# Two mixtures of experts on one core: gate and up weights packed into full tiles, 64-column tiles in a down product, slot rows loaded by SyncE, and a shorter VectorE loop

## The chip, the cores and the metric

One NeuronCore of a Trainium2 chip runs the kernel. The metric is the device time of one execution in microseconds. All data are 32-bit floats; a matmul of such data stands in the trace as two MATMUL records, each one pass of the moving operand through the array.

## What is computed

Two layers, each an attention followed by a mixture of experts, over 2048 tokens (8 x 256) of width 512. The change is in the two mixtures. The first has 64 experts, 6 choices per token, hidden width 352, at most 384 tokens per expert, and a shared expert of hidden width 704 that every token passes. The second has 8 experts, 2 choices per token, hidden width 512, and clamps its gate and up values.

```python
def _L0_ffn_ref(hidden_states, gate_w, w_gate, w_up, w_down, sh_gate, sh_up, sh_down):
    scores = jax.nn.softmax(x @ gate_w.T, axis=-1)
    topk_w, topk_idx = jax.lax.top_k(scores, TOP_K)          # 6 of 64
    ...
    g = jnp.einsum('ecd,efd->ecf', buf, w_gate)              # f = 352
    u = jnp.einsum('ecd,efd->ecf', buf, w_up)
    eo = jnp.einsum('ecf,edf->ecd', jax.nn.silu(g) * u, w_down)
    gathered = eo[se, pos_c] * (sw * valid.astype(sw.dtype))[:, None]
    y = jnp.zeros_like(x).at[st].add(gathered).reshape(B, S, D)
    return y + _shared_swiglu(hidden_states, sh_gate, sh_up, sh_down)
```

The second mixture takes `gate = min(g, 7)`, `up = clip(u, -7, 7)` and `(up + 1) * gate * sigmoid(1.702 * gate)` before its down product.

## The kernel before

The program is a row of phases, with all engines meeting between them: layer 0's attention, `route_and_share` (router, shared expert, and the scatter of each token's normalised row into its experts' slots in HBM), `experts` (first mixture), layer 1's attention, and `moe1` (second mixture). Each engine runs its own list of instructions, in the order written; semaphores tie the lists together. Nothing is reordered by a planner.

**`route_and_share`, the shared expert.** For each of four blocks of 512 tokens, `up(n, k)` on TensorE (L646 to L653) makes six pairs of products, gate in `pg` and up in `pu`, for hidden rows in pieces of 128, 128, 128, 128, 96 and 96 (`FTS`). ScalarE takes the SiLU of `pg` (L513), VectorE multiplies it with `pu` into `h` (L533), and `down(n)` (L661) multiplies `h` with the down weights, four token tiles with six pieces each.

**`experts`.** TensorE, for each expert e, in this order (L929 on): `up` (gate and up products of e), `transposes` (of the next expert's rows), `down` of e. `up` takes the hidden rows in three pieces `FT0` of 128, 128 and 96: for each piece four matmuls into `pg` (L905) and four into `pu` (L908), each with w moving columns, where w is the number of slots that the expert's load asks for, one of 384, 256, 224 and 192 (`WIDTHS`, chosen by `by_width`). `down` (L920) makes for each slot tile of 128 slots three matmuls of 512 columns; `by_load` takes 2 slot tiles, or 3 where the load is above 256. With a load of up to 192 the second tile has 64 slots or fewer in use.

ScalarE takes the SiLUs (L799), copies the transposed rows to SBUF (L787), and issues the loads of the slot rows `xs` (L804, `reload`: after `meta_ready` and `tp_ready` of the expert before). VectorE multiplies `sg` and `pu` into `h` (L856), waits until all adds of the previous expert have landed (`added`), copies weights and token numbers of the next expert out of `xs` (`take_meta`, L842 and L843), and scales `po` into `eo` (L862). GpSimd adds the rows of `eo` to the result in HBM by indirect DMAs (L762; L765 is a small one that keeps the count of three). SyncE loads the weights (L748 to L751) of expert e+2 when `down` of e is done; weights, rows, `h` and `eo` have two buffers each, `po` has two.

**`moe1`.** Jobs of up to 384 slots of one expert. VectorE's loop over four pieces of the hidden width does per piece: clamp the gate (L2033), clamp the up value from PSUM (`up0`, L2040), clamp it again and add 1 (`up1`, L2043), gate times sigmoid (L2049), and the product `h` (L2052). TensorE's `down` waits for the last `h`; between it and the last up product stand the transposes of the next job.

## Time and profile before

| | |
|---|---|
| median of three runs | 2967.53 us (2965.09 to 2975.5) |
| the profiled execution, its own time | 2970.34 us |
| its span, first to last instruction | 2968.6 us |
| attention, layer 0, and router | 0 to 170 us |
| shared expert beside the scatter | 170 to 430 us |
| first mixture's experts | 430 to 1420 us |
| attention, layer 1 | 1420 to 2402 us |
| second mixture's router and scatter | 2402 to 2516 us |
| second mixture's jobs | 2516 to 2968 us |

The span of the profiled execution is 1.7 us under its own time, and that time is 2.8 us above the median. An engine's busy share is a mean over these stages; a stage is read by its own windows and by who waits for whom in it. In a timeline row, the number in brackets is how long the engine sat idle before the row, and what ended that.

### The profile page before, as it was taken

To read this page: it belongs to the slowest core of one execution; us is meant where nothing else is said; L and a number is where in the kernel's file an instruction comes from. 1 tells how busy PE (TensorE), PEld (TensorE's weight loads), DVE (VectorE), ACT (ScalarE), POOL (GpSimd) and SP (SyncE) were. 2 spreads that over 40 slices of the span, in tenths; PEclk is the share of its full clock that TensorE was granted. 3 is DMA by queue.
4 is the path that set the end of the run, shared out by engine and by line. 5 is a ranking of instruction groups with operands and counts; after the bars stand their busy time and mean duration, and the time that the engine had idled before them with its cause. 6 is when DMAs were issued, how large, how long until landed. Compare 5 with 4: busy or idle time off the path is not lost. (4 is left out here: it accounts for less than half of the span.)

```text
span 2968.6 us, 52348 instructions
## 1 busy us (share of the span) xinstructions
PE 2705.6 (91%) x15206; PEld 1854.9 (62%) x15207; DVE 1281.7 (43%) x3888; ACT 1039.5 (35%) x3134; POOL 1151.7 (39%) x1594
## 2 busy tenths in 40 slices
PE   7899979999999999998598998999999865999997
PEld 3454437777777767775476676766766552555654
DVE  6541111211111111111377878878778733343433
ACT  1120001111111111111387877777788810112221
POOL 1125702332322222222366756757757614111111
PEclk9999989999999999999799999999999955999999
DMA  6597626777777767775824516426335007354552
GB/s 252 208 418 302 253 94 191 233 237 223 239 217 223 234 186 223 223 224 141 234 61 115 136 48 140 109 64 150 78 77 143 2 2 289 95 151 144 167 164 76
DMA packets 211068, 502.26 MB, mean 169 GB/s; under 512 B 28568, under 2 KB 71832, under 8 KB 200656
## 3 DMA queue, kind: packets, MB, share of 16 engines
q1 hardware_dynamic: 153744, 361.44, 38.1%
q0 software_dynamic: 37312, 81.40, 11.8%
q10 hardware_dynamic: 19840, 57.32, 5.6%
q8 instruction: 84, 1.38, 0.2%
q14 instruction: 88, 0.72, 0.1%
HBM read 318.96 MB, written 184.52 MB: 170 GB/s over the span
## 5 line engine op out<-in xcount | busy, mean ns | idle before, releaser
L1175 POOL TENSOR_SCALAR q_prob<-q_prob,q_norm 128x256 f32<-128x256 f32 x1024 | 493.4, 500 | 311.9 <-DVE q_norm L1409 311.9
L762 POOL DMA_INDIRECT rows_added<-e_eo,e_back x129 | 200.5, 1554 | 728.1 <-DVE e_eo L862 688.9
L920 PE MATMUL e_po<-e_wd,e_h 128*128 128x512 f32 (+1 forms) x774 | 343.5, 593 | 1.2 <-issue 0.7
L368 PE MATMUL q_tps<-g_ident,q_prob 128*128 128x128 f32 x2048 | 279.4, 280 | 59.3 <-POOL q_prob L1175 57.9
L799 ACT ACTIVATE e_sg<-e_pg 128x192 f32<-128x192 f32 (+6 forms) x192 | 66.4, 347 | 714.1 <-PE e_pg L905 511.6
L905 PE MATMUL e_pg<-e_xt,e_wg 128*128 128x224 f32 (+6 forms) x1536 | 312.3, 347 | 4.5 <-DVE e_h L856 3.7
L908 PE MATMUL e_pu<-e_xt,e_wu 128*128 128x224 f32 (+6 forms) x1536 | 310.2, 345 | 0.0
L368 PEld LDWEIGHTS q_tps<-g_ident,q_prob 128*128 128x128 f32 x2048 | 221.1, 142 | 126.5 <-POOL q_prob L1175 106.6
L905 PEld LDWEIGHTS e_pg<-e_xt,e_wg 128*128 128x128 f32 (+1 forms) x1536 | 268.2, 182 | 48.6 <-issue 32.9
L1300 ACT ACTIVATE q_prob<-q_masked,q_ntop 128x256 f32<-128x256 f32 x512 | 256.3, 502 | 106.6 <-DVE q_ntop L1407 105.6
L908 PEld LDWEIGHTS e_pu<-e_xt,e_wu 128*128 128x128 f32 (+1 forms) x1536 | 267.0, 182 | 13.9 <-issue 1.3
L1394 DVE CUSTOM_DVE_ANT_0 q_masked<-q_score,q_mask 128x256 f32<-128x256 f32 x512 | 196.0, 420 | 179.1 <-PE q_score L1547 150.6
L856 DVE TENSOR_TENSOR e_h<-e_sg,e_pu 128x192 f32<-128x192 f32 (+6 forms) x192 | 72.0, 376 | 404.5 <-PE e_pu L908 379.3
L920 PEld LDWEIGHTS e_po<-e_wd,e_h 128*128 128x128 f32 (+1 forms) x774 | 142.0, 190 | 156.8 <-issue 155.8
L1300 ACT ACTIVATE q_prob<-q_score,q_ntop 128x256 f32<-128x256 f32 x512 | 232.2, 457 | 0.0
L1956 POOL DMA_INDIRECT out<-x_eo,x_token x45 | 69.5, 1544 | 387.1 <-DVE x_eo L2064 312.7
L1292 ACT ACTIVATE q_probt<-q_tps 128x512 f32<-128x512 f32 x256 | 152.3, 595 | 78.2 <-PE q_tps L368 76.0
L1417 DVE COPY q_probt<-q_tps 128x512 f32<-128x512 f32 x256 | 174.7, 682 | 4.2 <-PE q_tps L368 4.0
L1396 DVE TENSOR_REDUCE q_top<-q_score 128x2 f32<-128x512 f32 x256 | 175.4, 685 | 0.0
L1547 PE MATMUL q_score<-q_ks,q_qs 64*128 64x512 f32 x512 | 131.0, 509 | 24.3 <-ACT q_prob L1300 12.3
L1577 PE MATMUL q_ot<-q_probt,q_vv 128*32 128x128 f32 x4096 | 144.1, 284 | 0.0
L2105 PE MATMUL x_po<-x_wd,x_h 128*128 128x512 f32 x296 | 132.5, 603 | 11.8 <-DVE x_h L2052 8.1
(248 smaller groups left out, 3968.9 us busy)
## 6 DMA issues: line engine op xcount, KB each, us to landing
e_wg<-in_w_gate SPq DMA_DIRECT2D x64, 704.0 KB, 4.5
e_wu<-in_w_up SPq DMA_DIRECT2D x64, 704.0 KB, 6.4
expert_slots<-z_zero SPq DMA_DIRECT2D x32, 1160.0 KB
e_xs<-expert_slots ACTq DMA_DIRECT2D x63, 580.0 KB, 7.1
e_wd<-in_w_down SPq DMA_DIRECT2D x128, 256.0 KB, 8.0
q_ks<-split SPq DMA_DIRECT2D x128, 256.0 KB, 5.7
x_wgu<-in_gate_up SPq DMA_DIRECT2D x15, 2048.0 KB, 8.4
split<-q_high SPq DMA_DIRECT2D x80, 256.0 KB, 2.6
```

Of the source, the lines that this page charges most:

```text
L368: mm = pe.transpose(psum[:, c * P:(c + 1) * P], src[:, c * P:(c + 1) * P], t.ident[:, :])
L762: pool.indirect_dma_start(out=d["y"], out_offset=bass.IndirectOffsetOnAxis(ap=back[p][:, s:s + 1], axis=0), in_=eo[p][:, s, :], in_offset= ...
L905: mm = pe.matmul(pg[q][0:m, 0:w], wg[p][:, c, f:f + m], xt[p][:, c, 0:w], start=(c == 0), stop=(c == DC - 1))
L908: mm = pe.matmul(pu[q][0:m, 0:w], wu[p][:, c, f:f + m], xt[p][:, c, 0:w], start=(c == 0), stop=(c == DC - 1))
L920: mm = pe.matmul(po[(CT * p + s) % 2][:, :], h[p][0:m, k, s * P:(s + 1) * P], wd[p][0:m, k, :], start=(k == 0), stop=(k == NF - 1))
L1175: pool.tensor_scalar(half, half, norm[(b * NU + u) % NN][:, k:k + 1], 1.0, ALU.mult, ALU.mult).then_inc(prob_ready, 1)
L1292: act.activation(probt[v // 2 % 2][:, 2 * pr + 1, :, :], tps[:, 1, :].rearrange("p (n q) -> p n q", q=P), ACT.Copy).then_inc(probt1_ready, 1)
L1300: act.activation(prob[(b * NU + i) % NP][:, k % 2, (k // 2) * S:(k // 2 + 1) * S], src, ACT.Exp, bias=ntop[i % 2][:, k:k + 1], accum_out=t ...
L1394: step.later(dve.tensor_tensor_reduce(out=masked[:, i % 2, k, :], in0=score[i % 2][:, k, 0:S], in1=mask[:, s, :], scale=1.0, scalar=FMIN, ...
L1396: step.later(dve.reduce_max(top[:, 2:4], score[i % 2][:, :, S:2 * S], axis=AX.X))
L1417: dve.tensor_copy(probt[v // 2 % 2][:, 2 * pr, :, :], tps[:, 0, :].rearrange("p (n q) -> p n q", q=P)).then_inc(probt0_ready, 1)
L1577: mm = pe.matmul(ot[32 * c:32 * c + 32, s * P:(s + 1) * P], vv[:, n, 4 * g2 + c, par * HD:par * HD + 2 * HD], probt[j % 2][:, c, n, :], st ...
```

## The change

- **Packed gate and up.** In the shared expert, gate and up weights lie side by side: five pairs of full pieces, and then one tile of 64 gate and 64 up columns. In `experts` there are 704 columns: first the mixed tile (64 gate, 64 up), then 32 gate and 32 up columns, then two pairs of 128. The 32+32 columns are multiplied as two 64-column tiles of the array, one with the left half of the slots, one with the right half. ScalarE and VectorE move the parts to where they meet (64 partitions of `sg`, and `narrow`).
- **64-column tiles in the down product.** For a load of up to 192 (`halved`) the second slot tile is made as two 64-column tiles, one for each half of the 512 output columns; the result, the scaling and the add have 256 columns, with two half rows per token.
- **Slot rows by SyncE.** `xs` is loaded by SyncE behind the weights, in four DMAs per expert instead of one by ScalarE.
- **`moe1`.** 1 is added to the up bias once; `up1` is gone, its maximum is taken in the instruction that makes `h`. The piece loop has two widths, 384 and 128.

```diff
-WIDTHS = (CAP, 2 * P, 2 * P - 32, 2 * P - 64)
+WIDTHS = (CAP, 2 * P, 2 * P - 32, P + HALF)
...
@@ route_and_share
             def up(n, k):
-                for w, psum, done in ((wg, pg, gate_done), (wu, pu, up_done)):
+                for g, psum, done in ((0, pg, gate_done), (1, pu, up_done))[:2 if k < FTS else 1]:
+                    f = (2 * k + g) * P
                     for c in range(DC):
-                        mm = pe.matmul(psum[k % 2][0:m, :], w[:, c, f:f + m], t.xt[:, c, ds(n * NTOK, NTOK)], start=(c == 0), stop=(c == DC - 1))
+                        mm = pe.matmul(psum[k % 2][:, :], wgu[:, c, f:f + P], t.xt[:, c, ds(n * NTOK, NTOK)], start=(c == 0), stop=(c == DC - 1))
                     mm.then_inc(done, 1)
...
-                    for k, (f, m) in enumerate(FTS):
-                        mm = pe.matmul(po[s % 2][:, :], h[0:m, k, s * P:(s + 1) * P], wd[0:m, k, :], start=(k == 0), stop=(k == NF - 1))
+                    for k in range(NF):
+                        r = slice(0 if k < FTS else FH, P)
+                        mm = pe.matmul(po[s % 2][:, :], h[r, k, s * P:(s + 1) * P], wd[r, k, :], start=(k == 0), stop=(k == NF - 1))
...
@@ experts: SyncE
+            def load_weights(e, p):
+                sp.dma_start(wgu[p][:, :, :], d["w_gate_up"][ds(e, 1), :, :, :].rearrange("o p c f -> (o p) c f")).then_inc(weights_in[p], 16)
+                sp.dma_start(wd[p][FQ:P, 0, :], d["w_down"][ds(e, 1), 0:FQ + FH, :].rearrange("o f d -> (o f) d")).then_inc(weights_in[p], 16)
+                for k in range(1, NF):
...
+                    sp.dma_start(xs[p][0:HALF, 1, :], rows(P, HALF)).then_inc(xs_in[p], 16)
+                    sp.dma_start(xs[p][HALF:P, 1, :], rows(P if halved else P + HALF, HALF)).then_inc(xs_in[p], 16)
...
+            def next_weights(e, p):
+                sp.wait_ge(out_done, CT * (e + 1))
+                load_weights(e, p)
+            def next_rows(e, p):
+                sp.wait_ge(tp_ready, CT * (e - 1))
+                sp.sem_inc(rows_used, 1)
+                sp.wait_ge(meta_ready, 4 * (e - 1))
...
+            with sp.Fori(1, E0 // 2 - 1) as j:
                 for p in range(2):
+                    next_weights(2 * j + p, p)
+                    next_rows(2 * j + p + 1, 1 - p)
...
@@ experts: ScalarE
+                        act.activation(sg[q][FH:P, 0:w], pg[q][0:FH, 0:w], ACT.Silu).then_inc(silu_ready, 1)
+                        act.wait_ge(up_done, u + 1)
+                        for n in range(2):
+                            at = FH * n + FQ
+                            act.activation(narrow[p][at:at + FQ, 0:w // 2], pu[q][FH * n:FH * n + FQ, 0:w // 2], ACT.Silu).then_inc(silu_ready, 1)
...
-                act.wait_ge(meta_ready, 2 * (e + 1))
-                act.wait_ge(tp_ready, CT * (e + 1))
-                load_rows(e + 2, p)
...
@@ experts: TensorE
-                        pe.wait_ge(h_ready, u + 1)
+                        pe.wait_ge(h_ready, HN * e + H0[k])
...
+                            for c in range(DC):
+                                for n in range(2):
+                                    mm = pe.matmul(pu[q][FH * n:FH * (n + 1), 0:w // 2], wgu[p][:, c, f + P:f + P + FH],
+                                                   xt[p][:, c, w // 2 * n:w // 2 * (n + 1)], start=(c == 0), stop=(c == DC - 1))
...
+                            if s == 1 and halved:
+                                for c in range(2):
+                                    mm = pe.matmul(po[(CT * p + s) % 2][HALF * c:HALF * (c + 1), 0:DH], h[p][:, k, P:P + HALF],
+                                                   wd[p][:, k, DH * c:DH * (c + 1)], start=(k == 0), stop=(k == NF - 1))
+                                continue
...
@@ moe1: VectorE
-                    dve.tensor_scalar(up1[k % 2][:, 0:w], up0[k % 2][:, 0:w], -LIMIT, 1.0, ALU.max, ALU.add).then_inc(up1_ready, 1)
...
-                    dve.tensor_tensor(h[p][:, k, 0:w], gate[k % 2][:, 0:w], up1[k % 2][:, 0:w], ALU.mult).then_inc(h_ready, 1)
-                    dve.wait_ge(h_ready, u + 1)
+                    dve.scalar_tensor_tensor(out=h[p][:, k, 0:w], in0=up[k % 2][:, 0:w], scalar=1.0 - LIMIT, in1=gate[k % 2][:, 0:w],
+                                             op0=ALU.max, op1=ALU.mult).then_inc(h_ready, 1)
```

`H0 = (1, 2, 5)` and `HN = 5`: VectorE counts `h_ready` five times per expert (64 rows, twice 32 rows, two full pieces). So TensorE's third piece waits until all three parts of the mixed piece are in `h`.

**Order on TensorE, `up` at the narrowest width (192 slots).** The first fence is the kernel before, the second the changed one; `e_pg` and `e_pu` are the PSUM tiles, "x4" is four matmuls in a row.

```order
L903 ISA
L905 MATMUL e_pg<-e_xt,e_wg 128x192 x4
L908 MATMUL e_pu<-e_xt,e_wu 128x192 x4
L903 REGISTER_ALU
L905 MATMUL e_pg<-e_xt,e_wg 128x192 x4
L908 MATMUL e_pu<-e_xt,e_wu 128x192 x4
L903 REGISTER_ALU
L905 MATMUL e_pg<-e_xt,e_wg 96x192 x4
L908 MATMUL e_pu<-e_xt,e_wu 96x192 x4
```

```order
L961 ISA
L963 MATMUL e_pg<-e_xt,e_wgu 128x192 x4
L972 MATMUL e_pu<-e_xt,e_wgu 64x96 x8
L961 REGISTER_ALU
L963 MATMUL e_pg<-e_xt,e_wgu 128x192 x4
L967 MATMUL e_pu<-e_xt,e_wgu 128x192 x4
L961 REGISTER_ALU
L963 MATMUL e_pg<-e_xt,e_wgu 128x192 x4
L967 MATMUL e_pu<-e_xt,e_wgu 128x192 x4
```

Six runs of four matmuls of 192 columns have become five, and eight matmuls of 64 weight columns and 96 moving columns. The mixed piece, which has the longest way to `h`, stands first.

**Order on TensorE, `down` for a load of up to 192.** First the kernel before (its two-tile branch), then the halved branch of the changed one.

```order
L915 ISA
L918 ISA
L920 MATMUL e_po<-e_wd,e_h 128x512 x3
L918 REGISTER_ALU
L920 MATMUL e_po<-e_wd,e_h 128x512 x3
```

```order
L980 ISA
L983 ISA
L993 MATMUL e_po<-e_wd,e_h 128x512
L986 REGISTER_ALU
L993 MATMUL e_po<-e_wd,e_h 128x512
L986 REGISTER_ALU
L993 MATMUL e_po<-e_wd,e_h 128x512
L983 REGISTER_ALU
L990 MATMUL e_po<-e_wd,e_h 64x256 x6
```

The second slot tile's three matmuls of 512 columns are six of 64 weight columns and 256 moving columns, in three pairs; in the first tile a wait stands between the pieces.

**Order on SyncE in `experts`.** First the body of the loop before, where one expert's weights follow another's; then the changed one ahead of its loop, weights of one expert and rows of the next but one, an order that its loop repeats.

```order
L748 ISA
L748 DMA e_wg<-in_w_gate 128x1408
L749 DMA e_wu<-in_w_up 128x1408
L751 DMA e_wd<-in_w_down 128x512
L751 ISA
L751 DMA e_wd<-in_w_down 128x512
L751 ISA
L751 DMA e_wd<-in_w_down 96x512
```

```order
L756 DMA e_wgu<-in_w_gate_up 128x2816
L757 DMA e_wd<-in_w_down 96x512
L759 DMA e_wd<-in_w_down 128x512 x2
L725 TENSOR_LOAD m_load
L725 ISA x2
L726 COMPARE_AND_BRANCH
L766 DMA e_xs<-expert_slots 64x580
L767 DMA e_xs<-expert_slots 64x580
L769 DMA e_xs<-expert_slots 128x580
L770 DMA e_xs<-expert_slots 128x580
```

The rows have moved from ScalarE's queue to a place behind the weights in SyncE's.

## Rows read from the trace of the kernel before

**Rows 1.** The page, part 1: busy time of each engine, its share, instructions

```profile
PE 2705.6 (91%) x15206; PEld 1854.9 (62%) x15207; DVE 1281.7 (43%) x3888; ACT 1039.5 (35%) x3134; POOL 1151.7 (39%) x1594
```

**Rows 2.** Windows: PE, PEld, DVE, ACT, POOL busy (x), granted clock, DMA share, GB/s

```profile
170.00:430.00 260.00, 252.08 (x586) 107.47 (x586) 53.91 (x140) 20.48 (x29) 95.33 (x99) 1.00 0.62 250
...
430.00:1420.00 990.00, 951.09 (x4362) 732.83 (x4362) 184.64 (x459) 137.32 (x322) 284.30 (x194) 0.98 0.74 218
...
2516.00:2968.00 452.00, 415.83 (x1436) 246.03 (x1436) 173.30 (x382) 90.54 (x134) 69.50 (x45) 0.98 0.43 134
```

**Rows 3.** Waits, first mixture: who waited for what, us in total, times, longest

```profile
PE e_pg L905 <- DVE e_h L856: 3.7, 2, 2.9
...
DVE e_eo L862 <- DVE e_back L843: 38.5, 45, 0.9
```

**Rows 4.** Timeline of TensorE, one first-mixture expert: start, duration, line, tile, count

```profile
566.15 1.46 PE L905 MATMUL e_pg<-e_xt,e_wg 128*96 128x192 f32 x8
...
568.75 1.04 PE L368 MATMUL e_tp<-g_ident,e_xs 128*128 128x128 f32 x8
...
569.62 5.32 PE L920 MATMUL e_po<-e_wd,e_h 128*128 128x512 f32 x12
...
574.78 1.68 PE L905 MATMUL e_pg<-e_xt,e_wg 128*128 128x224 f32 x8
```

**Rows 5.** Groups by shape: SiLUs of 128 gate rows, two per expert

```profile
L799 ACT ACTIVATE e_sg<-e_pg 128x192 f32<-128x192 f32 x62 | 20.2, 330 | 256.2 <-PE e_pg L905 144.3 <-issue 111.6
...
L799 ACT ACTIVATE e_sg<-e_pg 128x224 f32<-128x224 f32 x52 | 18.6, 357 | 225.8 <-PE e_pg L905 142.6 <-issue 83.1
...
L799 ACT ACTIVATE e_sg<-e_pg 128x256 f32<-128x256 f32 x12 | 4.6, 383 | 55.9 <-PE e_pg L905 48.5 <-issue 7.4
```

**Rows 6.** Timeline of TensorE in the attention: 32-column tiles and their neighbours

```profile
1703.03 1.08 PE L1577 MATMUL q_ot<-q_probt,q_vv 128*32 128x128 f32 x32
...
1704.04 0.50 PE L1547 MATMUL q_score<-q_ks,q_qs 64*128 64x512 f32 x2
...
1709.54 1.89 PE L1464 MATMUL q_out<-q_wv,q_xt 128*128 128x256 f32 x8
...
1711.37 0.86 PE L1577 MATMUL q_ot<-q_probt,q_vv 128*32 128x128 f32 x24
```

**Rows 7.** Timeline of TensorE in the router: 64 moving columns, 128x128 weights

```profile
156.96 1.00 PE L629 MATMUL r_pu<-r_gate_wt,r_xts 128*128 128x64 f32 x8
...
157.80 0.61 PE L368 MATMUL r_pg<-g_ident,r_xns 128*128 128x128 f32 x4
```

**Rows 8.** Timeline, first mixture: VectorE and GpSimd around one add

```profile
575.74 1.41 DVE L862 TENSOR_SCALAR e_eo<-e_po,e_weight 128x512 f32<-128x512 f32 x2 [0.84 <-PE e_po L920]
...
578.01 0.39 DVE L856 TENSOR_TENSOR e_h<-e_sg,e_pu 128x224 f32<-128x224 f32 x1 [0.86 <-PE e_pu L908]
...
578.03 1.56 POOL L762 DMA_INDIRECT rows_added<-e_eo,e_back  x1 [9.58 <-DVE e_eo L862]
...
588.77 0.17 DVE L842 COPY e_weight<-e_xs 128x2 f32 x1 [4.32 <-issue]
...
589.88 1.41 DVE L862 TENSOR_SCALAR e_eo<-e_po,e_weight 128x512 f32<-128x512 f32 x2 [0.88 <-DVE e_back L843]
```

**Rows 9.** DMA queues, 560 to 1400 us: packets, MB, share of 16 engines

```profile
q1 hardware_dynamic: 37840, 118.97, 40.4%
...
q0 software_dynamic: 18048, 31.47, 21.4%
```

**Rows 10.** Timeline of the shared expert: its last SiLU, and the wait before down

```profile
337.20 0.59 ACT L513 ACTIVATE r_sg<-r_pg 96x512 f32<-96x512 f32 x1 [6.27 <-PE r_pg L652]
...
341.46 4.99 PE L661 MATMUL r_po<-r_wd,r_h 128*128 128x512 f32 x11 [0.86 <-DVE r_h L533]
```

**Rows 11.** Second mixture: VectorE's second clamp; waits of TensorE there

```profile
2577.85 0.36 DVE L2043 TENSOR_SCALAR x_up<-x_up 128x384 f32<-128x384 f32 x1
...
PE x_po L2105 <- DVE x_h L2052: 8.1, 11, 1.7
```

More of the change, by code:

```diff
@@ L31 @@
 ZA = 2 * B
-FT0 = [(f, min(P, F0 - f)) for f in range(0, F0, P)]
+FT0 = (F0 + P - 1) // P
+FH, FQ = 64, 32
 FS = 704
-FTS = [(0, P), (P, P), (2 * P, P), (3 * P, P), (4 * P, 96), (4 * P + 96, 96)]
+FTS = FS // P
 NTOK = 512
@@ L690, in experts @@
         ph = Phase(nc, ctx, "e_")
-        NF = len(FT0)
-        wg = [ph.sb(f"wg{p}", [P, DC, F0]) for p in range(2)]
-        wu = [ph.sb(f"wu{p}", [P, DC, F0]) for p in range(2)]
+        NF = FT0
+        NW = 4
+        HN, H0, HS = NF + 2, (1, 2, 5), (1, 4, 5)
+        wgu = [ph.sb(f"wgu{p}", [P, DC, 2 * F0]) for p in range(2)]
         wd = [ph.sb(f"wd{p}", [P, NF, D]) for p in range(2)]
@@ L705, in experts @@
         po = [ph.ps(f"po{p}", [P, D]) for p in range(2)]
+        narrow = [ph.sb(f"narrow{p}", [P, CAP // 2]) for p in range(2)]
         weights_in = [ph.sem(f"weights_in{p}") for p in range(2)]
         xs_in = [ph.sem(f"xs_in{p}") for p in range(2)]
-        adding, added, meta_ready = ph.sems("adding added meta_ready")
+        adding, added, meta_ready, rows_used = ph.sems("adding added meta_ready rows_used")
         tp_ready, xt_ready, gate_done, up_done, silu_ready, h_cleared, h_ready, out_done, eo_ready = ph.sems(
@@ new lines, in load_rows, with rows, body @@
+            def load_rows(e, p):
+                def rows(at, n):
+                    return d["slots"][ds(e * CAP + at, n), :]
+                def body(n, halved):
+                    sp.dma_start(xs[p][0:HALF, 1, :], rows(P, HALF)).then_inc(xs_in[p], 16)
+                    sp.dma_start(xs[p][HALF:P, 1, :], rows(P if halved else P + HALF, HALF)).then_inc(xs_in[p], 16)
+                    if n == CT:
+                        sp.dma_start(xs[p][:, 0, :], rows(0, P)).then_inc(xs_in[p], 16)
+                        sp.dma_start(xs[p][:, 2, :], rows(2 * P, P)).then_inc(xs_in[p], 16)
+                    else:
+                        sp.dma_start(xs[p][0:HALF, 0, :], rows(0, HALF)).then_inc(xs_in[p], 16)
+                        sp.dma_start(xs[p][HALF:P, 0, :], rows(HALF, HALF)).then_inc(xs_in[p], 16)
+                by_load(sp, e, body)
@@ L758, in body @@
                     pool.wait_ge(eo_ready, 2 + CT * (e + 1))
-                    pool.wait_ge(meta_ready, 2 * (e + 1))
+                    pool.wait_ge(meta_ready, 4 * (e + 1))
                     pool.sem_inc(adding, 1)
                     for s in range(n):
+                        if s == 1 and halved:
+                            pool.indirect_dma_start(out=half_rows, out_offset=bass.IndirectOffsetOnAxis(ap=back[p][:, s:s + 1], axis=0),
+                                                    in_=eo[p][:, s, 0:DH], in_offset=None, compute_op=ALU.add).then_inc(added, 16)
+                            continue
@@ L836, in _, with body @@
                 dve.memset(h[p][:, :, :], 0.0).then_inc(h_cleared, 1)
[L837 removed]
+                dve.memset(wd[p][0:FQ, 0, :], 0.0).then_inc(h_cleared, 1)
+            dve.wait_ge(h_cleared, 4)
             def take_meta(j, e, p):
[L840 to L841 removed]
+                def body(n, halved):
+                    dve.wait_ge(xs_in[p], 64 * (j + 1))
                     dve.tensor_copy(weight[p][:, 0:n], xs[p][:, 0:n, ds(e + WCOL, 1)].rearrange("p s o -> p (s o)")).then_inc(meta_ready, 1)
[L843 removed]
+                    if not halved:
+                        dve.tensor_tensor(back[p][:, 0:n], xs[p][:, 0:n, IDCOL], t.spare_row[:, 0:n], ALU.max).then_inc(meta_ready, 3)
+                        return
+                    dve.tensor_tensor(back[p][:, 0:1], xs[p][:, 0:1, IDCOL], t.spare_row[:, 0:1], ALU.max).then_inc(meta_ready, 1)
+                    for k in range(2):
+                        at = slice(HALF * k, HALF * (k + 1))
+                        dve.tensor_tensor(back[p][at, 1:2], xs[p][at, 1:2, IDCOL + 1 + k], t.spare_row[at, CT:CT + 1], ALU.max).then_inc(meta_ready, 1)
                 by_load(dve, e, body)
@@ L2027, in one_job, with hidden @@
                 dve.wait_ge(meta_ready, 2 * (job + 1))
-                by_load(dve, job, lambda m: hidden_and_out(job, j, p, e, m * P, m))
-            def hidden_and_out(job, j, p, e, w, m):
+                load = dve.value_load(t.job_load[0:1, ds(job, 1)], min_val=0, max_val=T)
+                with dve.If(load > P):
+                    hidden(job, p, e, JC)
+                with dve.Else():
+                    hidden(job, p, e, P)
+                by_load(dve, job, lambda m: weigh(job, p, m))
+            def hidden(job, p, e, w):
                 def clamp_gate(k):
```

191 lines of the change are left out of this document (103 added, 88 removed).

## The prediction

> **What bounds the kernel now.** I read the page's busy shares first, then windows, then who waits for whom, then single timelines. TensorE is busy 2705.6 of 2968.6 us, no other engine over 43% [rows 1]. The windows say where that holds: 252 of 260 us in the shared expert, 951 of 990 us in the first mixture, 416 of 452 us in the second mixture's jobs, all at a granted clock of 0.98 or more, so at the 2.4 GHz level [rows 2]. In the first mixture TensorE's waits for the engines that feed it are almost nothing: 3.7 us for `h` [rows 3]. There a microsecond taken from TensorE is a microsecond of the kernel, as long as nothing else is nearly as long per expert. One thing is: VectorE's `eo` waits 45 times for the step ahead of it (`e_back`), which itself waits for the adds of the expert before [rows 3]. I come back to it.
>
> **One expert now.** At 192 slots a run of four matmuls (8 passes) takes 1.30 us: two of them from 566.15 to 568.75. The transposes take 0.87 us, `down` 5.16 us for 12 passes of 512 columns, 0.43 us each [rows 4]. So 6 x 1.30 + 0.87 + 5.16 = 13.8 us per expert at 192; runs scale with columns, 1.52 us at 224, 1.73 at 256, 2.60 at 384 (proportion). How many experts of each: two full-piece SiLUs per expert, so 62 is 31 experts at 192, 52 is 26 at 224, 12 is 6 at 256 [rows 5]; of 64 one is left, at 384. The 31 are just those that take the halved branch, as its limit is 192 too.
>
> **Do two 64-column tiles run at once?** No 64-column tile is in this trace; the nearest row is the attention's, of 32 columns. There 32 passes of 128 moving columns take 1.01 us to the next start [rows 6]. One after the other they would take four times as many rounds: the transposes' pass of 128 columns costs 0.87/8 = 0.109 us [rows 4], 32 of them 3.5 us, 8 rounds of four 0.87. So the tiles do run side by side, at no loss but 0.14 us for the block. A change of tile shape has a price of its own: `q_out`'s 8 passes of 256 columns take 1.83 us up to the 32-column tiles, against 1.73 by proportion [rows 6], so 0.1 us a change. I take 0.19 us for in and out. A rule of the Trainium skill speaks against the full factor: "TensorE: Matmul & The Clock Gate", section "Measured speedup vs the span model", gives 2.38x for three column tiles of 512. By it a pair would gain a factor of about 1.6 and not 2, an estimate from that page, and the sum below would lose some 17 us. I go by the row.
>
> A second bound is the loading of weights: passes of only 64 moving columns with 128 weight columns follow each other at 0.84/8 = 0.105 us [rows 7], where the columns alone would need half of the transposes' 0.109. So a pair of tiles with 96 moving columns costs between 0.081 us (columns) and 0.105 us (weights) per round.
>
> **Packed gate and up, first mixture.** Six runs become five and a half-run of 8 rounds. Half-run: 0.65 to 0.84 us at 192, 0.76 to 0.84 at 224, 0.87 at 256, 1.30 at 384. Saved, less 0.19 for two changes of shape: 0.46 (or 0.27) x 31, 0.57 (or 0.49) x 26, 0.67 x 6, 1.1 x 1 = 14.3 + 14.8 + 4.0 + 1.1 = 34 us, or 8.4 + 12.7 + 4.0 + 1.1 = 26. I take 30. The extra small steps on ScalarE (two narrow SiLUs) and VectorE (two narrow products) lie beside TensorE's two pieces of 128, 2.6 us long.
>
> **Halved second down tile.** Six passes of 512 (2.58 us) become 6 rounds of 256 (1.29 us): 1.29 - 0.19 = 1.10 us, times 31 = 34 us.
>
> **Shared expert.** Four blocks lose one gate run or up run of 8 passes of 512 each: 4 x 8 x 0.43 = 13.8 us. Given back: the last tile has no up product behind which its SiLU can hide. Now TensorE waits 0.86 us for `h`, after an up run; the SiLU takes 0.59 us [rows 10] and a hand-over of some 0.17 us, so each wait grows by 0.76, four times 3.0 us. And the last down piece has 64 rows of the array instead of 96: if that is a tile shape of its own, as the score's is [rows 6], 16 times 0.19 = 3.0 us. Left: 7.8 us (10.8 without the last). The scatter by GpSimd in the same stage is busy 95 of 260 us [rows 2] and is not in the way.
>
> **Second mixture.** The clamp that is removed stands between the last up product and `h`: it starts at 2577.85 and takes 0.36 us, some 0.39 with its hand-over. TensorE waited 11 times for that `h`, 8.1 us in all [rows 11], and at most 0.39 of each wait can go: 4.3 us. I add 0.7 for other waits, 5 us in all; the new product with two operations is bounded by the removed one's price from below (no dearer) and by 0.2 us more per job from above (15 jobs, 3 us). Jobs of two tiles now clamp 384 instead of 256 columns; TensorE's 3.4 us per piece there covers that.
>
> **The loop that comes next.** `eo` of expert e ends at 575.74 + 1.41 = 577.15; GpSimd starts its adds 0.88 us later; at 588.77 they have landed and VectorE copies the next numbers; the next `eo` ends at 591.29 [rows 8]. Counted from the end of `down` (574.78 [rows 4]), the next `eo` ends 16.5 us later, whatever TensorE does. With a period of 13.8 us that is 2.7 us after its own `down`; with the new period of a 192 expert, 13.8 - 0.37 - 1.10 = 12.35 us, it would be 4.15. Who waits for that: VectorE must then make the three parts of the mixed piece, about 0.86 + 0.8 us later (the row at 578.01 starts 0.86 after `eo` [rows 8]), and TensorE's third piece needs them at 1.30 + 0.75 + 0.19 + 2.60 = 4.8 us after `down`. So 3.1 us of lateness are free and 1 us would be a stall. In the 16.5, `eo` now has 256 columns for its second tile (-0.35) and two small copies come on top (+0.3), so 1.0 us stays over. What may shorten the rest: the second add of a halved expert moves half the bytes, and the adds share the 16 DMA engines with the weights (61.8% of their time for the two queues [rows 9]) and no longer with the rows at the same time, which now come behind the weights. No row has that price; I bound it by 0 and 1 us and, as both effects point one way, take 0.7. Left is a stall of 0.3 us, x 31 = 9 us lost; the ends are 31 us and 0.
>
> The weights themselves go out when `down` ends, ahead of the rows in one queue now, so they can only come earlier. SyncE waits for `meta_ready` before the rows; what is queued behind that wait is the next expert's weights, due a period later, and the wait ends with the adds, 14.0 us after the `down` before (574.78 to 588.77), about 1.6 us into a period of 12.35: no harm. The move of the rows also frees ScalarE from that same wait. I cost it at nothing; if the SiLUs' cover were gone, it would be a stall of the size above.
>
> **Sum.** 30 + 34 + 7.8 + 5 - 9 = 68 us. The profiled execution took 2970.3 us; 2970.3 - 68 = 2902, and the median shown is 2.8 us below the profiled one: 2899.
>
> **Rivals.**
> 1. *The adds bound the first mixture.* For it: 45 of the waits are already of that kind. Nothing shortens the loop, and the stall is 31 us: total gain 46, time 2922. Against it: the rows leave the adds' company.
> 2. *Tiles overlap only in part*: each pair waits for its weights or for its partner, a factor of 1.6 instead of 2. Down: 2.58/1.6 = 1.61 instead of 1.29, x 31 = 10 us; half-runs 0.81 at 192 and 0.95 at 224 instead of my middle 0.75 and 0.80: 2 + 4 us, and 1 for the wide ones: 17 less, 2916. For it: no 64-column tile was seen. Against it: the 8 rounds of 32-column tiles.
> 3. *Tiles of 64 columns do not overlap, and each small pass has the floor of 0.105 us.* Then up has 16 passes of 0.105 = 1.68 us for a run of 1.30: -0.57 x 31 (with 0.19) and -0.36 x 26, -0.2 x 6; down -0.19 x 31: -25 - 6 = -31 us, plus 12.8 of the other stages: 18 us slower, 2986. It decides as soon as pairs take over 0.16 us per round at 192. Against it stand the 32 passes in 1.01 us.
> 4. *More than I say*: no stall, no change of shape for 64 rows, loads hidden: 34 + 34 + 10.8 + 5 = 84, time 2884.
>
> **Chances.** My forecast (2888 to 2912) 0.52, rival 1 0.22, rival 2 0.10, rival 4 or beyond 0.10, rival 3 0.03, and 0.03 for something within 9 us of now (0.3%, about what a measurement of this kernel tells from no change), a stall at every expert that eats it all. The range reaches from rival 4 to a little over rival 1: 2880 to 2930. Faster 0.94, same 0.03, slower 0.03.
>
> **What would show it.** In the profile after: `e_po` of 64 columns starting in pairs a few ns apart, 6 rounds in about 1.3 us; the half-run in 0.65 to 0.84 us; a period of 12.3 to 12.7 us for 192 experts; TensorE's waits for `h` before down in the shared expert at 1.6 us; `x_po`'s waits at about 0.25 us. Wrong if TensorE waits tens of us for `e_h` in the first mixture (rival 1, with `e_back` ahead of `e_eo`), or if pairs start a full pass apart (rival 3).

## The result

The changed kernel takes 2944.38 us (median of 5 runs, 2939.42 to 2946.14) against 2965.09 us before (5 runs, 2962.37 to 2975.5): a ratio of 0.9923, 95% interval 0.991 to 0.9937. It is 21 us faster where I had forecast 66, and outside the range of 2880 to 2930.

The two profiled executions differ by 24.2 us (2968.6 and 2944.4). A stage is cut here at the first start of a tile that is new in it, and its length compared:

| stretch | before | after | saved |
|---|---|---|---|
| start to the end of the first mixture's first `down` | 457.9 | 457.9 | 0.0 |
| from there to the end of its 64th `down` | 938.0 | 921.5 | 16.5 |
| to the first `q_out` | 24.6 | 23.3 | 1.3 |
| attention and second router's start (same code), to the first `w_tp` | 981.5 | 976.9 | 4.6 |
| to the first `x_pu` (same code) | 123.1 | 123.2 | -0.1 |
| from there to the end | 443.5 | 441.7 | 1.8 |

The 4.6 us of the attention are no effect of the change: an execution of the kernel before with one wait moved in another stage (e7 below) has 977.0 there, and the executions of the experiments on the changed kernel 972.6 to 980.0. So the length of this one stage tells nothing under some 5 us, and of the 24.2 us some 19 are the change's.

The first stretch holds the shared expert, which did get 5.0 us shorter, and gives nothing. Its start came 4.3 us later (169.93 and 174.20): 1.1 us in the stage ahead, 3.1 in the router, whose clock stayed at 0.50, the lower level, for longer. Windows of 150 to 160 us, before and after:

```profile
150.00:160.00 10.00, 10.00 (x69) 10.00 (x68) 2.82 (x5) 4.46 (x12) 5.90 (x11) 0.71 1.04 398
```

```profile
150.00:160.00 10.00, 10.00 (x51) 10.00 (x50) 2.37 (x5) 3.48 (x9) 4.68 (x8) 0.50 0.99 368
```

Later executions of the same code have 0.50, 0.68 and 1.00 there, so I don't put this down to the change. And behind the shared expert TensorE waits longer for its first data: 10.7 us for slot rows and 5.8 for `e_wd`, where it had 13.6 and 0.85, so 2.1 us more in all.

The page after, part 1, in the columns of [rows 1]:

```profile
PE 2655.9 (90%) x15872; PEld 1807.3 (61%) x15873; DVE 1297.7 (44%) x4021; ACT 1071.8 (36%) x3262; POOL 1151.6 (39%) x1594
```

TensorE lost 49.7 us of busy time, twice what the kernel gained. Work did go; the time didn't follow it. The windows of the shared expert, the first mixture and the second mixture's jobs, in the columns of [rows 2]:

```profile
174.20:424.30 250.10, 244.41 (x554) 102.21 (x554) 53.39 (x139) 20.49 (x29) 95.38 (x99) 1.00 0.63 254
442.80:1379.30 936.50, 907.47 (x5052) 689.56 (x5052) 210.15 (x634) 168.03 (x447) 278.98 (x189) 0.98 0.76 219
2502.70:2944.40 441.70, 408.20 (x1417) 240.61 (x1415) 155.68 (x319) 87.46 (x130) 69.51 (x45) 0.98 0.43 134
```

Where it stayed away is told by the waits in the first mixture, after, against [rows 3]:

```profile
PE e_pg L963 <- DVE e_h L911: 25.6, 11, 9.6
PE e_pg L963 <- DMA e_wd<-in_w_down: 5.8, 1, 5.8
...
DVE e_weight L884 <- issue: 335.3, 61, 15.0
...
DVE e_eo L920 <- DVE e_back L891: 14.9, 20, 0.8
```

TensorE's wait for `h` went from 3.7 to 25.6 us. VectorE's wait is now in front of `e_weight`, the first thing it does behind its wait for the adds.

**TensorE's own work: the pairs run side by side, the changes of shape cost more than forecast.** The timeline of one halved expert of 192 slots, with nothing waited for; compare [rows 4]:

```profile
561.78 1.46 PE L963 MATMUL e_pg<-e_xt,e_wgu 128*128 128x192 f32 x8
563.17 0.88 PE L972 MATMUL e_pu<-e_xt,e_wgu 128*64 128x96 f32 x16
563.98 1.57 PE L963 MATMUL e_pg<-e_xt,e_wgu 128*128 128x192 f32 x8
565.38 1.46 PE L967 MATMUL e_pu<-e_xt,e_wgu 128*128 128x192 f32 x8
...
570.16 2.74 PE L993 MATMUL e_po<-e_wd,e_h 128*128 128x512 f32 x6
572.83 1.52 PE L990 MATMUL e_po<-e_wd,e_h 128*64 128x256 f32 x12
574.27 0.46 PE L963 MATMUL e_pg<-e_xt,e_wgu 128*128 128x224 f32 x1
```

Read start to start. The half-run takes 0.81 us (563.17 to 563.98) where a run takes 1.30; the run in front of it takes 1.39 and the one behind it 1.40. That is 3.60 us for the three. In the single records of the trace the two matmuls of a pair start 7 to 8 ns apart, and a pair follows the pair before it by 0.083 us (the same half-run in e2 below). The columns alone need 0.081, half of a pass of the run (1.30/8), so the eight rounds are 0.66 us of the 0.81, at full overlap. What is left, 3.60 - 2.60 - 0.66 = 0.34 us, is the price of going into the other tile shape and out of it: the first start in the new shape is 0.10 us late and the second 0.05, and on the way back both are 0.10 late.

The halved tile takes 1.44 us (572.83 to 574.27) where half of `down` took 2.58. Its rounds follow each other by 0.216 us, half of a full pass of 0.43, so six are 1.30 us, and in and out cost 0.34 us again: 0.09 ahead of the tile, 0.15 in it, 0.10 behind it. A period is cut at the end of `down`, so the two delays of the way back, 0.19 us, fall in the next expert's. In e5 below, where TensorE never waits for `h`, the run behind a halved tile takes 1.50 us (597.66 to 599.16), and 1.39 behind a whole one (585.16 to 586.55):

```profile
596.21 1.52 PE L988 MATMUL e_po<-e_wd,e_h 128*64 128x256 f32 x12
597.66 1.57 PE L961 MATMUL e_pg<-e_xt,e_wgu 128*128 128x192 f32 x8
599.16 0.88 PE L970 MATMUL e_pu<-e_xt,e_wgu 128*64 128x96 f32 x16
```

The whole period, from the end of one `down` to the next, is 12.41 us for a 192 expert that waits for nothing; it was 13.83. For 224 it went from 15.11 to 14.71, for 256 from 16.39 to 16.08, for the one of 384 from 24.20 to 23.35. The period of an expert behind a halved one is 0.19 longer, 12.60 at 192 and 14.90 at 224 (e1 and e5); the 16.08 and 23.35 stand behind halved ones and contain it. Over the 63 periods from the first to the last `down` (30 of 192, 26 of 224, 6 of 256, 1 of 384; 25 of the 192 and 224 ones behind a halved one) this gives 30 x 1.42 + 26 x 0.40 + 6 x 0.31 + 0.85 - 25 x 0.19 = 51.0 us. Only 16.5 of them arrived; 34.5 us were lost again:

- *Expert 1* has 20.4 us where it had 16.4 (and should have 16.1): 4.3 lost.
- *Three late adds*, at experts 29, 44 and 56: periods of 19.04, 25.07 and 22.16 us where 14.71, 12.60 and 12.41 are undisturbed. The kernel before had lost 0, 4.6 and 1.0 us there. So 4.3 + 7.9 + 8.7 = 21 us more. This is one execution: e4, whose code is the same from expert 2 on, lost 6 us less at these three.
- The rest, some 9 us, in experts next to a halved one: after a period of 12.41 comes one of up to 15.9 that should be 12.60 or 14.90.

The late adds deserve a look. GpSimd's timeline around the first of them, after and before (start, duration, and in brackets the idle time ahead of it):

```profile
844.58 1.56 POOL L816 DMA_INDIRECT rows_added<-e_eo,e_back  x1 [9.39 <-DVE e_eo L920]
852.56 1.55 POOL L816 DMA_INDIRECT rows_added<-e_eo,e_back  x1 [6.43 <-issue]
854.42 1.31 POOL L819 DMA_INDIRECT rows_added<-e_eo,g_spare_to  x1 [0.30 <-issue]
864.01 1.56 POOL L816 DMA_INDIRECT rows_added<-e_eo,e_back  x1 [8.28 <-DVE e_eo L920]
```

```profile
853.61 1.56 POOL L762 DMA_INDIRECT rows_added<-e_eo,e_back  x1 [10.02 <-DVE e_eo L862]
861.96 1.55 POOL L762 DMA_INDIRECT rows_added<-e_eo,e_back  x1 [6.80 <-issue]
863.81 1.31 POOL L765 DMA_INDIRECT rows_added<-e_eo,g_spare_to  x1 [0.30 <-issue]
871.61 1.56 POOL L762 DMA_INDIRECT rows_added<-e_eo,e_back  x1 [6.48 <-DVE e_eo L862]
```

Normally the second add of an expert follows the first by 1.86 us. Here it is issued 8 us behind it. The first add landed at 852.11, and the second starts 0.45 us later, at 852.56. Three adds are held in this way, and they are the same in both kernels: counted from 0, numbers 82, 128 and 163 of 192, in experts 27, 42 and 54. In all ten traces of this case, three held adds in each, the held add starts 0.39 or 0.45 us behind the landing of the one before it. The number doesn't move with the bytes either, as the halved experts' adds carry fewer of them. Before, the slack of a 15.1 us period swallowed the first of them; its row stood in the trace of before, and I had not looked for it. What follows on VectorE and TensorE, after:

```profile
860.45 0.17 DVE L884 COPY e_weight<-e_xs 128x2 f32 x1 [9.88 <-issue]
860.52 0.15 DVE L886 TENSOR_TENSOR e_back<-e_xs,g_spare_row 128x2 uint32<-128x2 f32 x1
861.72 1.41 DVE L920 TENSOR_SCALAR e_eo<-e_po,e_weight 128x512 f32<-128x512 f32 x2 [1.04 <-issue]
863.44 0.39 DVE L907 TENSOR_TENSOR e_h<-e_sg,e_pg 64x224 f32<-64x224 f32 x1 [0.31 <-issue]
```

```profile
864.49 1.86 PE L963 MATMUL e_pg<-e_xt,e_wgu 128*128 128x224 f32 x4 [2.67 <-DVE e_h L911]
...
1094.19 2.29 PE L963 MATMUL e_pg<-e_xt,e_wgu 128*128 128x192 f32 x6 [9.62 <-DVE e_h L911]
```

The adds land at 859.2 (VectorE's wait ends there). Only then come the numbers, then `eo`, whose `down` had ended at 856.0, then GpSimd's next add at 864.01, 4.8 us behind the landing, and then `h`, for which TensorE waits.

### The profile page after: what moved, and what is told of

Same layout as the page of the kernel before. It is cut to its first block and busy times, and to the rows that moved or that the text cites. A ratio compares the mean times of both kernels' runs of the same rounds, so it can differ in the third digit from the quotient of the medians.

```text
span 2944.4 us, 55280 instructions
## 1 busy us (share of the span) xinstructions
PE 2655.9 (90%) x15872; PEld 1807.3 (61%) x15873; DVE 1297.7 (44%) x4021; ACT 1071.8 (36%) x3262; POOL 1151.6 (39%) x1594
## 5 line engine op out<-in xcount | busy, mean ns | idle before, releaser
L816 POOL DMA_INDIRECT rows_added<-e_eo,e_back x98 | 152.4, 1555 | 700.9 <-DVE e_eo L918 359.0
L963 PE MATMUL e_pg<-e_xt,e_wgu 128*128 128x192 f32 (+3 forms) x1536 | 326.7, 356 | 31.5 <-DVE e_h L911 25.6
L963 PEld LDWEIGHTS e_pg<-e_xt,e_wgu 128*128 128x128 f32 x1536 | 270.8, 193 | 79.1 <-issue 34.3
L993 PE MATMUL e_po<-e_wd,e_h 128*128 128x512 f32 x588 | 265.4, 597 | 1.5 <-issue 1.5
L967 PE MATMUL e_pu<-e_xt,e_wgu 128*128 128x192 f32 (+3 forms) x1024 | 208.2, 347 | 0.0
L967 PEld LDWEIGHTS e_pu<-e_xt,e_wgu 128*128 128x128 f32 x1024 | 184.6, 192 | 4.6
L993 PEld LDWEIGHTS e_po<-e_wd,e_h 128*128 128x128 f32 x588 | 107.3, 191 | 113.9 <-issue 113.6
L905 DVE TENSOR_TENSOR e_h<-e_sg,e_pu 128x192 f32<-128x192 f32 (+3 forms) x128 | 48.3, 377 | 251.5 <-PE e_pu L967 250.9
L856 ACT ACTIVATE e_sg<-e_pg 64x192 f32<-64x192 f32 (+3 forms) x64 | 21.8, 341 | 366.2 <-PE e_pg L963 366.2
L1620 PE MATMUL q_score<-q_ks,q_qs 64*128 64x512 f32 x512 | 130.1, 505 | 24.6 <-ACT q_prob L1373 12.6
L2066 ACT ACTIVATE x_sig<-x_gate 128x384 f32<-128x384 f32 (+2 forms) x60 | 28.0, 466 | 320.8 <-DVE x_gate L2112 320.8
```

What stands on the lines that cost most here:

```text
L816: pool.indirect_dma_start(out=d["y"], out_offset=bass.IndirectOffsetOnAxis(ap=back[p][:, s:s + 1], axis=0), in_=eo[p][:, s, :], in_offset= ...
L963: mm = pe.matmul(pg[q][:, 0:w], wgu[p][:, c, f:f + P], xt[p][:, c, 0:w], start=(c == 0), stop=(c == DC - 1))
L967: mm = pe.matmul(pu[q][:, 0:w], wgu[p][:, c, f + P:f + 2 * P], xt[p][:, c, 0:w], start=(c == 0), stop=(c == DC - 1))
L993: mm = pe.matmul(po[(CT * p + s) % 2][:, :], h[p][:, k, s * P:(s + 1) * P], wd[p][:, k, :], start=(k == 0), stop=(k == NF - 1))
```

## The experiments

All take the changed kernel and edit it, unless they say otherwise. "Total" is the time from the end of the first `down` of the first mixture to the end of the 64th, in the profiled execution; it leaves the disturbances of other stages out.

| run | median us | ratio to before (95%) | total us | 192 period |
|---|---|---|---|---|
| before | 2965.09 | 1 | 938.0 | 13.83 |
| after | 2944.38 | 0.9923 (0.991 to 0.9937) | 921.5 | 12.41 |
| e1_swap | 2918.83 | 0.9844 (0.9829 to 0.986) | 898.5 | 12.41 |
| e2_nohalf | 2948.76 | 0.9949 (0.9934 to 0.9964) | 925.1 | 13.53 |
| e3_nohalf_swap | 2945.61 | 0.9932 (0.9916 to 0.9947) | 919.8 | 13.53 |
| e4_rows_act | 2944.19 | 0.9934 (0.9918 to 0.9951) | 913.8 | 12.41 |
| e5_late | 2916.32 | 0.9822 (0.9804 to 0.9839) | 890.2 | 12.41 |
| e6_late_rows | 2919.11 | 0.9832 (0.9816 to 0.9848) | 892.5 | 12.41 |
| e7_before_swap | 2980.2 | 1.0038 (1.0023 to 1.0053) | 951.8 | 13.83 |
| e8_spare64 | 2952.61 (1 run) | | 930.9 | 12.41 |

**e1_swap: `eo` ahead of the wait for the adds.**

```diff
                 by_width(dve, e, hidden)
+                by_load(dve, e, body)
                 if not first:
                     dve.wait_ge(added, 16 * CT * e)
                 if not last:
                     take_meta(j + p, e + 1, 1 - p)
-                by_load(dve, e, body)
```

> Only the place of one wait moves: in the first mixture VectorE writes eo of expert e first, and waits for the adds of the expert before and takes the slot numbers of the next expert only behind it. Theory A (the adds are the new bound): after the change 64 experts should save 56.6 us by their undisturbed periods (31 x 1.43, 25 x 0.40, the rest 1.9) and saved 16.6; 20 of the 40 lost sit in three places where the adds of an expert are issued 8 us apart, some 15 in experts that follow a halved one, 4.4 at expert 1. With eo out of the loop the adds of e start 1.5 us behind the landing of those before in place of 4.8, the loop falls below the 12.41 us period, the 15 us come back and of the 20 more than half: 2914 us (2908 to 2924), and the undisturbed periods stay 12.4 and 14.7. Rival B (transfers bound: the weights and slot rows fill the queue, and the adds land late for that): the same landing times behind down, gain under 8 us, 2938 to 2946. Rival C (the narrow tiles themselves cost more than their rows): no change at all.

Measured 2918.83 us, inside theory A's 2908 to 2924, with nothing but the place of one wait changed. The undisturbed periods stayed at 12.41 and 14.71. Waits, first mixture:

```profile
PE e_pg L962 <- DVE e_h L911: 8.7, 2, 7.9
PE e_pg L962 <- DMA e_wd<-in_w_down: 5.8, 1, 5.8
...
DVE e_weight L884 <- issue: 64.6, 63, 9.5
```

TensorE's waits for `h` fall from 25.6 us in 11 to 8.7 in 2, VectorE's for the adds from 335 to 65 us. The periods behind halved experts are 12.60 and 14.90 throughout. That of expert 29 is undisturbed again, that of 56 is 1.4 us over, and that of 44 is still 11 us over, as three full adds of expert 42 go ahead of it. Rivals B and C both forbade such a gain.

**e2_nohalf and e3_nohalf_swap: no halved tile, without and with the swap.**

```diff
             with eng.Else():
-                with eng.If(load > P + HALF):
-                    body(CT - 1, False)
-                with eng.Else():
-                    body(CT - 1, True)
+                body(CT - 1, False)
```

> The changed kernel with the halved second down tile switched off in all 31 experts of up to 192 rows; all else stays. Theory A: TensorE gives up 31 x 1.03 = 32 us of work, but its periods become 13.4 and more, the adds fit in again, and what was lost behind halved experts (15 us) and most of the 20 us at the three late adds returns: 2940 to 2948 us, level with the changed kernel, so the halved tile as it stands brings nothing. Rival B (transfers bound): the same answer, as a period of 13.4 us also gives them room. Rival C (the packed gate and up, not the halved tile, is what under-delivered, the halved one brings its 32 us): 2968 to 2978 us, slower than both.

> Both edits of the two runs before: no halved tile, and eo ahead of the wait for the adds. Theory A: nothing but expert 1 and the slow adds is lost, so 2965 - 26 (packed, first mixture) - 5 (shared) - 6 (second mixture) + 4 (expert 1) + 1 to 4 = 2934 to 2938 us, 20 us or more above e1_swap, which is the halved tile's own worth. Rival C: the packed part is worth less than 26 us and this stays above 2942.

e2 took 2948.76 us, 4.4 above the changed kernel, and its total is 3.6 us longer. The halved tile takes 1.12 us from its own period (13.53 to 12.41) and gives 0.19 to the next, so 31 x 0.93 = 28.8 us of work in all, and it brought about 4. With the swap under both, e3 against e1, it brings 26.8 us by the medians and 21.3 by the totals. The saving was there all along, and the loop of the adds took it. Here is the same expert shape without the halved tile, TensorE's timeline, with the same 0.81 us for the half-run (604.09 to 604.90):

```profile
602.69 1.46 PE L960 MATMUL e_pg<-e_xt,e_wgu 128*128 128x192 f32 x8
604.09 0.88 PE L969 MATMUL e_pu<-e_xt,e_wgu 128*64 128x96 f32 x16
604.90 1.57 PE L960 MATMUL e_pg<-e_xt,e_wgu 128*128 128x192 f32 x8
606.30 1.46 PE L964 MATMUL e_pu<-e_xt,e_wgu 128*128 128x192 f32 x8
```

e3 missed its expectation: 2945.61 for 2934 to 2938. Its periods say why. Packed gate and up bring 0.30 us at 192 (13.83 to 13.53), 0.40 at 224, 0.51 at 256 (16.39 to 15.88) and 1.05 at 384 (24.20 to 23.15), in all 31 x 0.30 + 26 x 0.40 + 6 x 0.51 + 1.05 = 23.8 us for 64 experts, not 26. Two places stay long besides, expert 44 by 9.6 us where the kernel before had 4.6, and expert 1 by 2.

**e4_rows_act: slot rows of the first two experts by ScalarE.** The first lines are SyncE's, the last two ScalarE's, ahead of its first copy; `row_loader[0]` is the same `load_rows` with ScalarE as the issuing engine.

```diff
-            load_rows(0, 0)
             load_weights(0, 0)
-            load_rows(1, 1)
             load_weights(1, 1)
...
+            row_loader[0](0, 0, act)
+            row_loader[0](1, 1, act)
```

> The changed kernel with the slot rows of experts 0 and 1 alone issued by ScalarE, as in the kernel before, so that the first weights stand at the head of SyncE's queue. Theory A: the wait for e_wd before the first expert (5.80 us) goes back to about 1, and with expert 1's wait 4 to 6 us come back: 2938 to 2941 us. Rival: the first weights land no earlier, because both queues share the same engines; under 1.5 us.

The time is 2944.19 us: nothing. The period of expert 1 did fall to 18.4 us, but the rows, now beside the weights, come later: from the last matmul of the shared expert to the first `down`'s end it is 41.5 us instead of 34.2. The router of this execution ended 10 us early, but e6, with the same edit and no such start, has 40.2 us there against 33.9 in e5. The rival was right in its effect, if not in its words: rows and weights now move at the same time, and what one gains the other gives.

**e5_late and e6_late_rows: the numbers taken one expert later.**

```diff
                 by_width(dve, e, hidden)
-                if not first:
-                    dve.wait_ge(added, 16 * CT * e)
-                if not last:
-                    take_meta(j + p, e + 1, 1 - p)
+                if late:
+                    dve.wait_ge(added, 16 * CT * (e - 1))
+                    dve.sem_inc(adds_seen, 1)
+                take_meta(j, e, p)
                 by_load(dve, e, body)
```

> One step further than e1_swap, and the rest as in the changed kernel: VectorE takes the slot numbers of expert e not one expert ahead but just before it writes eo of e, and there waits only for the adds of e - 2, whose buffer it reuses. Adds that land late then hold no part of h, up to about a whole period late. Theory A (the adds loop is all that was lost beside expert 1): the wait behind the slow adds, 8.7 us at expert 44 in e1_swap, and the small ones behind halved experts go; only expert 1 stays 4 us long, so the first mixture takes 880 to 886 us from the first down to the last (921.5 in the changed kernel, 898.5 in e1_swap), and the time is 2898 to 2908 us. Rival B (transfers bound): slot rows now start later in SyncE's queue and meet the weights; the periods of 12.41 us stretch to 12.8 or more, and the time stays at 2915 or goes above it.

> e5_late with the slot rows of experts 0 and 1 issued by ScalarE as well (the edit of e4_rows_act). In e4 the period of expert 1 fell from 20.4 to 18.4 us. Theory: 2 to 4 us below e5_late by the trace, between the last down of the shared expert and the second expert of the first mixture, which the timing can only just tell. Rival: nothing.

In e5 the waits of TensorE for `h` are gone altogether, though GpSimd still held the same three adds. Waits, first mixture:

```profile
PE e_pg L961 <- DMA e_wd<-in_w_down: 8.1, 6, 5.3
PE e_po L991 <- issue: 3.2, 3, 1.6
PE e_tp L370 <- issue: 1.6, 1, 1.6
PE e_tp L370 <- ACT e_xt L841: 0.3, 1, 0.3
```

Expert 44 is at 12.6 us, 56 undisturbed. The total is 890.2 us, 8.3 below e1 and 31.3 below the changed kernel, though 4 above what I expected; the next thing to be late are the weights, 2.8 us in five waits beside expert 1's 5.3. The time itself missed its range, 2916.32 for 2898 to 2908, and lies where rival B put it. But rival B's mechanism is out: the periods are 12.40 and not 12.8. By the medians e5 is only 2.5 us below e1, within what the runs scatter. In its profiled execution the attention took 980.0 us against e1's 975.1, in the same code; whether that is chance was not tried. e5, e6 and e1 are the three fastest versions, 1.8, 1.7 and 1.6% below the kernel before. e6 missed its 2 to 4 us below e5 and is 2.8 us above it. It shows e4's answer once more: expert 1 falls to 18.0 us and the first `down` ends later. Its expert 46 was 6.2 us over besides, for which the trace names nothing.

**e7_before_swap: e1's edit in the kernel before.**

> The kernel before with only the edit of e1_swap. Theory A: before the change only 7.1 us of the first mixture were above its undisturbed periods, 5.2 of them at experts 41 and 44, so the same edit that was worth 25 us behind the change is worth 1 to 4 here: 2961 to 2965 us. Rival (the edit is good by itself, whatever the tiles): 2945 or less.

Both theories fell. The kernel gets slower, by 0.38%, and its total by 13.8 us: eleven 192 periods are 0.75 us longer, expert 44's 2.0 and 56's 1.9. ScalarE's timeline around one of them, and the same place in the kernel before:

```profile
536.02 0.39 ACTq L804 DMA_DIRECT2D e_xs<-expert_slots  x1
538.11 0.55 ACT L799 ACTIVATE e_sg<-e_pg 128x192 f32<-128x192 f32 x2 [9.33 <-PE e_pg L904]
```

```profile
533.70 0.42 ACTq L804 DMA_DIRECT2D e_xs<-expert_slots  x1
535.81 0.62 ACT L799 ACTIVATE e_sg<-e_pg 128x192 f32<-128x192 f32 x2 [8.11 <-issue]
```

`down` ended at 533.24 and 532.16. In the kernel before, ScalarE issues the slot rows itself, and waits for `meta_ready` before it does. The swap moves the taking of the numbers behind `eo`, so the rows go out 2.8 us behind `down` instead of 1.5, and the first SiLU, which is queued behind them, starts at +4.9 instead of +3.7. TensorE's third piece waits for it, by its waits in the first mixture of e7:

```profile
PE e_pg L904 <- DVE e_h L856: 12.9, 13, 4.7
```

By this reading the part of the change that I costed at nothing, the slot rows moved to SyncE, is what makes a late `meta_ready` harmless, and so what makes e1 possible. No run has the rows alone moved, so that is argued from the two timelines. What the move was worth in the changed kernel itself was not tried either: with the halved tile the numbers come later than before, so I would expect undoing it to cost.

**e8_spare64: 64 spare rows instead of 16 in each add that stands for an unused tile** (their sums go to rows that nobody reads).

> The changed kernel, but the add of spare rows that stands for each unused third add moves 64 rows in place of 16 (their sums go to rows that nobody reads). In every run so far, before and after the change, GpSimd issued the adds numbered 82, 128 and 163 about 8 us behind their predecessors, at whatever time these came. If the issue is held by a count of moved rows, 48 rows more for each expert move these places to lower numbers and there are more of them; if by a count of adds or by the other instructions, they stay at 82, 128 and 163. The time itself is expected above the changed kernel, 2950 to 2990 us, as the adds take longer.

The held adds moved. GpSimd's timeline at the first and third:

```profile
791.58 1.56 POOL L816 DMA_INDIRECT rows_added<-e_eo,e_back  x1 [8.75 <-DVE e_eo L918]
793.44 1.56 POOL L813 DMA_INDIRECT rows_added<-e_eo,e_back  x1 [0.30 <-issue]
799.55 1.43 POOL L819 DMA_INDIRECT rows_added<-e_eo,g_spare_to  x1 [4.55 <-issue]
...
1159.78 1.56 POOL L816 DMA_INDIRECT rows_added<-e_eo,e_back  x1 [9.39 <-DVE e_eo L918]
1167.00 1.55 POOL L813 DMA_INDIRECT rows_added<-e_eo,e_back  x1 [5.66 <-issue]
```

They are now numbers 71 (expert 23) and 142 (expert 47) where they were 82 (expert 27) and 163 (expert 54); 128, the third full add of the expert with 384 slots, stayed. In rows moved up to the hold: 27 x 272 + 128 = 7472 in the other kernels, 23 x 320 + 256 = 7616 here; and 14,928 and 15,232 for the later one. So they go roughly by the number of moved rows, about every 7,500, and not by the number of adds. Rows alone are not the whole count: here 7616 had gone out without a hold, and the other kernels held the add that would have made 7600. What else counts was not tried. Long periods followed here too, at experts 25 and 49 (8.5 and 6.9 us over), and those of 29 and 56 were undisturbed again or nearly (14.71 and 12.63). That the count of three full adds in a row is what holds number 128 fits, but no run varied it.

## Why the prediction failed, step by step

- **What bounds the kernel.** Right: TensorE, as long as nothing else was nearly as long per expert. I named the thing that was, and sized it too small.
- **Two 64-column tiles run at once.** Right: a round takes 0.216 us at 256 columns where a full pass of 512 takes 0.43. Rivals 2 and 3 are out. The half-run's 0.81 us is rival 2's figure, but 0.15 of it are changes of shape and its rounds are at the lower bound. (Rival 3's own terms for `up` add up to 28 us and not 25; it changes nothing.)
- **A change of tile shape: the second step that failed.** I took 0.19 us for in and out; it measured 0.34 around column tiles. [rows 6] had it: besides the 0.1 us ahead of the 32-column tiles, their 32 passes took 0.14 longer than the columns needed. I saw that, booked it as a loss "for the block" and left it out of the sum. Halved tile: 28.8 us for 34, as 31 x 0.15 are missing.
- **Packed gate and up, first mixture.** 23.8 us for 30. With 0.34 for the shapes, 64 times 0.15 goes from my upper end of 34 and leaves 24. The other half of the working, rounds between 0.081 and 0.105 us, came out at the lower bound: 0.083 at 96 columns and 0.096 at 112. So the loading of weights doesn't limit them.
- **Shared expert.** 5.0 us for 7.8. A block of four tiles went from 62.93 to 61.68 us (TensorE's starts of `down` behind their waits, 278.52 and 341.46, then 278.73 and 340.41), 1.25 x 4. The wait ahead of `down` grew by 0.63 (0.86 to 1.49), less than my 0.76. The change of shape for the 64-row piece was again mis-sized: four starts are late, 522, 533, 519 and 533 ns apart against 429, so 0.39 us for each of 16 token tiles, 6.3 us for my 3.0. 13.8 - 2.5 - 6.3 = 5.0. The 96-row pieces of before had no such price (430, 433, 428 and 428 ns).
- **Second mixture.** 1.8 us for 5. The clamp is gone and the product with two operations is no dearer (558 ns at 384 columns for both), as forecast. But TensorE's waits for that `h` only went from 8.1 [rows 11] to 6.8 us; the row of after:

```profile
PE x_po L2186 <- DVE x_h L2129: 6.8, 11, 1.3
```

  Ten of the eleven waits went from 0.64 to between 0.53 and 0.59 us. Only the last gave the clamp's full size, 1.73 to 1.28. Four more waits ahead of `x_po`, which the trace puts down to `issue`, went from 3.6 to 3.8 us. I had let the whole 0.39 us lie on the path of each wait; most of it must have lain beside something, by my reading the wait for the sigmoid. That was not tested.
- **The loop of the adds: the first and largest step that failed.** I put it at -9 us, with 31 as its end, and the chance of that at 0.22. It cost 30 (34.5 less expert 1's). That this is near the 31 of rival 1 is chance: rival 1 has 1 us at each of 31 experts, and here three places hold 21 of the 30. The working took one steady add, from 575.74 to 591.29 [rows 8], and gave it to every halved expert. Two things were missing. Three adds in 192 are issued 8 us late, which alone is 21 us, and nothing in a working from one typical expert can show them. And an expert that runs late starts its own adds late: the 4.8 us from landing to the next add, of which VectorE's numbers, `eo` and GpSimd's start are all in series, are paid in every period, so a halved expert's lateness passes on to the next. That is the 9 us; with `eo` ahead of the wait (e1) they are gone.
- **SyncE issues rows and weights, at nothing.** Wrong at the first two experts: the weights stand behind the rows, and TensorE waits 2.1 us more ahead of the first expert and 4.3 in expert 1; e4 shows that the order can't be mended for free. In the steady state the step held, and e7 points to a benefit of it that I had named in half a sentence and not counted.
- **The rule on column tiles.** The Trainium skill's "TensorE: Matmul & The Clock Gate", section "Measured speedup vs the span model", gives 2.38x for three column tiles; my estimate from it was a factor of 1.6 for a pair. Here a round of a pair took 0.216 us for 0.43 before, a factor of 2, so this trace goes by the 32-column row of before [rows 6] and not by that estimate.

The forecast of 68 us was 30 + 34 + 7.8 + 5 - 9. By the runs it is 23.8 + 28.8 + 5.0 + 1.8 - 30 - 4.3 - 2.1 = 23. The shared expert's start, 4.3 us later in code that did not change, takes it to 19, and that is what the two traces show outside the attention (24.2 - 4.6 = 19.6). Of the 45 us that are missing from the forecast, some 21 are the loop of the adds (30 for 9), 14 the first three terms, almost all of it the changes of shape, 6 the first data, and 3 the second mixture.

## What to carry to other kernels

Before you count a saving on the busiest engine, list what else has a period nearly as long, and ask of its *worst* member, not of a typical one: how late may it come, and does the lateness pass on? An add that was held for 8 us was free at a period of 15.1 us and cost 4.3 us at 14.7 and 9.8 at 12.4. And when a row takes longer than your working says, find where the rest goes before you leave it out: the 0.14 us that I left out came back at 64 packed experts and 31 halved tiles. And look at what stands between a wait and the next start of the loop it guards: putting work that doesn't need the wait (`eo`) ahead of it was worth 25 us, more than the whole change.

The same edit did harm to the kernel before, where another engine (ScalarE) waited on what it made later. Who is queued behind each wait decides, so an edit's price belongs to one kernel and not to the edit.
